# Token stage of a mixture-of-experts and ternary FFN kernel: gate matrix folded through the up projection, h in f16 halves, one scan for the places

### Which function is being tuned?

```python
# 2048 tokens (2 x 1024) of 256; 8 experts of 256 -> 1024 -> 256, two per token, capacity 1024
dg, db, ug, ub = (cond @ m for m in (down_gamma, down_beta, up_gamma, up_beta))
act = relu(x @ (down_project * dg + db))          # 256 -> 64
h = act @ (up_project * ug + ub) + x              # 64 -> 256
logits = h @ Wg                                   # 8 experts
gates = softmax(logits); idx1 = argmax; idx2 = argmax of the rest
w1, w2 = gate1 / (gate1 + gate2 + 1e-9), gate2 / (gate1 + gate2 + 1e-9)
p1 = cumsum(mask1) - mask1                        # place of a token in its expert's queue
p2 = cumsum(mask2) - mask2 + sum(mask1)
xe[idx, pos] = h (where pos < 1024)
ye = gelu(xe @ W1 + b1) @ W2 + b2
x = x + ye[idx1, pos1] * w1 + ye[idx2, pos2] * w2
U = (cond @ W_dec + b_dec)                        # (256 + 1) x 30 per batch, "u" below
y = x @ (U[:-1] @ V) + U[-1] @ V
x = x + bit_linear(silu(depthwise_conv(bit_linear(y, w1))), w2)   # ternary weights
```

### Which lines change?

The gate weights are appended to the down projection as 8 more columns (x @ Wg), and the up weights are multiplied with Wg once, so that one small product per tile on relu's output and x @ Wg gives the logits without h. The up projection runs later, as three f16 products of halves scaled by 256, two tiles to a bank in six banks; h is no longer transposed. The masks are laid out by expert, one scan along them and two products replace the shifted sums, and the softmax's shares skip one division. One-hots are laid out with the tile index innermost and have 16-bit operands. VectorE makes the low halves of h and of the first expert's weights, which GpSimd made; GpSimd makes the low half of relu's output. The products of the one-hots stand ahead of u's on TensorE. Four small loads take the place of four added blocks of rows at the head of GpSimd's queue. The copy of x to DRAM follows the last block of h, and the sums of the absolute ternary weights move into the expert loop. The expert's first product waits for half of its cut weights.

```diff
+        act_x = early[0:H + E, DC * T:DC * T + T]
+        w_down = a[:, 4 * P:4 * P + B * DC * (H + E)].rearrange("p (b c h) -> p b c h", b=B, c=DC)
...
+            pool.iota(counting, [[1, P], [0, NT]], base=0, channel_multiplier=0,
+                      allow_small_or_imprecise_dtypes=True).then_inc(constants_made, 1)
+            for k in range(4):
+                pool.dma_start(nothing[:, k, :], cond[:, 0:4]).then_inc(result_added[k % 2], 16)
+                pool.tensor_tensor(act_lo[:, blk], act_x[0:H, blk], act_hi[:, blk], ALU.subtract).then_inc(act_low_cut, 1)
-            for i in range(NT):
-                pool.wait_ge(h_high_cut, i + 1)
-                pool.tensor_tensor(h_cut[:, i, D:2 * D], h_tok[:, i, :], h_cut[:, i, 0:D], ALU.subtract).then_inc(h_low_cut, 1)
-            for k in range(4):
-                pool.indirect_dma_start(out=x2_rows, out_offset=bass.IndirectOffsetOnAxis(ap=spare_rows[:, k:k + 1].bitcast(U32), axis=0),
-                                        in_=x_sb[:, k, :], in_offset=None, compute_op=ALU.add).then_inc(result_added[k % 2], 16)
...
+                act.activation(act_x[0:H, blk], ps[0:H, 4, :], ACT.Relu).then_inc(relu_done, 1)
+                act.activation(act_hi[:, blk], ps[0:H, 4, :], ACT.Relu).then_inc(act_high_cut, 1)
+            def cut_h(j):
+                act.wait_ge(h_done, j + 1)
+                act.activation(h_cut[:, 2 * j:2 * j + 2, 0:D], h_tok[:, 2 * j:2 * j + 2, :], ACT.Copy).then_inc(h_high_cut, 1)
...
+            def make_h(j):
+                two = slice(2 * j, 2 * j + 2)
+                dve.wait_ge(up_summed, j + 1)
+                dve.scalar_tensor_tensor(out=h_tok[:, two, :], in0=up_bank(j), scalar=1.0 / W_SCALE, in1=x_sb[:, two, :],
+                                         op0=ALU.mult, op1=ALU.add).then_inc(h_done, 1)
+            dve.tensor_tensor_scan(out=so_far, data0=carry, data1=masks[:, :], initial=0.0,
+                                   op0=ALU.mult, op1=ALU.add).then_inc(masks_summed, 1)
+            make_h(0)
+            make_h(1)
...
+            for j in range(2, PAIRS):
+                make_h(j)
...
+            for j in range(PAIRS):
+                dve.tensor_tensor(h_cut[:, two, D:2 * D], h_tok[:, two, :], h_cut[:, two, 0:D], ALU.subtract).then_inc(h_low_cut, 1)
...
-                mark(dve.tensor_tensor(hot_lo[:, c, :, :], iota16[:, :].unsqueeze(1).to_broadcast([P, NT, P]),
-                                       lo_f[:, c, :].unsqueeze(2).to_broadcast([P, NT, P]), ALU.is_equal))
+                mark(dve.tensor_tensor(hot_lo[:, c, :, :], counting, lo16[:, c, :].unsqueeze(1).to_broadcast([P, P, NT]), ALU.is_equal))
+                link(dve.tensor_tensor(hot_tok[:, c, :, :], counting[:, 0:NS, :], hi16[:, c, :].unsqueeze(1).to_broadcast([P, NS, NT]), ALU.is_equal))
...
+            dve.wait_ge(w_high_cut, Q)
+            for step in range(Q // 2):
+                cut_lo(0, step)
...
+                for i in range(n * TPB, (n + 1) * TPB):
+                    ins = pe.matmul(ps[:, 7, 320 + i * E:320 + (i + 1) * E], act_x[:, i * P:(i + 1) * P], gate_up[:, i // TB, :], start=True, stop=True)
...
+                    for m, (g, w) in enumerate(((act_hi, w_up_hi), (act_hi, w_up_lo), (act_lo, w_up_hi))):
+                        ins = pe.matmul(up_bank(j)[:, t, :], g[:, i * P:(i + 1) * P], w[:, i // TB, :], start=(m == 0), stop=(m == 2))
...
+            pe.matmul(ps[:, 4, 0:2 * NT * E], not_before[:, :], masks[:, :], start=True, stop=False)
+            pe.matmul(ps[:, 4, 0:2 * NT * E], ones16[:, :], so_far, start=False, stop=True)
...
+            pe.wait_ge(b1_turned, 2)
             for c in range(2):
+                pe.wait_ge(one_hots_made, c + 1)
+                for i in range(NT):
+                    last = pe.matmul(ps[:, 7, 0:NS], hot_lo[:, c, :, i], hot_tok[:, c, :, i], start=(c + i == 0), stop=(c == 1 and i == NT - 1))
             last.then_inc(places_summed, 1)
...
             pe.wait_ge(wdec_in, 16)
             for n in range(NU // 4):
                 for q in range(4):
                     m = n * 4 + q
                     ins = pe.matmul(ps[32 * q:32 * (q + 1), n, 0:UN], cond32[:, :], wdec[:, m * UN:(m + 1) * UN], start=True, stop=True)
```

More of the change, by code:

```diff
@@ L89, in moe_bitnet_program @@
         ident16 = sb("ident16", [P, P], F16)
-        before = sb("before", [P, P], F16)
+        not_before = sb("not_before", [P, P], F16)
         ones16 = sb("ones16", [P, P], F16)
@@ L138, in moe_bitnet_program @@
         logit, logit2, eq, ranked, expd, shifted = (
-            route[:, n * NT * E:(n + 1) * NT * E].rearrange("p (i e) -> p i e", e=E) for n in range(6))
-        place_m = route[:, 6 * NT * E:8 * NT * E].rearrange("p (c i e) -> p c i e", c=2, e=E)
+            route[:, n * NT * E:(n + 1) * NT * E].rearrange("p (e i) -> p e i", e=E) for n in range(6))
+        place_masked = route[:, 6 * NT * E:8 * NT * E]
+        place_m = place_masked.rearrange("p (e c i) -> p c i e", c=2, e=E)
         top = sb("top", [P, 2, NT], F32)
         best = sb("best", [P, 2, NT], F32)
-        mask = sb("mask", [P, 2, NT, E], F16)
+        masks = sb("masks", [P, 2 * NT * E], F16)
+        mask = masks[:, :].rearrange("p (e c i) -> p c e i", c=2, e=E)
         gap = sb("gap", [P, NT], F32)
@@ L296, in moe_bitnet_program @@
         xT_half1 = sem("xT_half1")
+        w_up_turned = sem("w_up_turned")
+        w_upT_done = sem("w_upT_done")
+        gate_summed = sem("gate_summed")
+        gate_copied = sem("gate_copied")
+        gate_done = sem("gate_done")
+        x_gate_done = sem("x_gate_done")
+        act_high_cut = sem("act_high_cut")
+        act_low_cut = sem("act_low_cut")
+        w_up_high_cut = sem("w_up_high_cut")
+        w_up_low_cut = sem("w_up_low_cut")
+        masks_summed = sem("masks_summed")
         down_summed = sem("down_summed")
@@ L483, in _, with save_h @@
             sp.dma_start(bdecT[:, :, :], b_dec[0:D * K].rearrange("(c p k) -> p c k", c=DC, p=P)).then_inc(small_in, 16)
-            for n in range(NBLK):
-                sp.wait_ge(h_low_cut, TPB * (n + 1))
+            sp.wait_ge(tokens_in[0], 16)
+            sp.dma_start(h_rows[T:T + P, D:ROW], x_sb[:, 0, 0:2 * E]).then_inc(shares_out, 16)
+            sp.dma_start(x2_rows[T:T + P, :], x_sb[:, 0, :]).then_inc(x_rows_out, 16)
+            def save_h(n):
+                sp.wait_ge(h_low_cut, TPB // 2 * (n + 1))
                 sp.dma_start(h_by_tile[:, n * TPB:(n + 1) * TPB, 0:D],
                              h_cut[:, n * TPB:(n + 1) * TPB, :].bitcast(F32)).then_inc(h_rows_out, 16)
[L489 to L493, removed]
+            save_h(0)
+            sp.dma_start(h_rows[T:T + P, 0:D], h_cut[:, 0, :].bitcast(F32)).then_inc(h_rows_out, 16)
+            for n in range(1, NBLK - 1):
+                save_h(n)
             sp.wait_ge(shares_made, 2)
             sp.dma_start(h_by_tile[:, :, D:ROW], shares.rearrange("p i s e -> p i (s e)")).then_inc(shares_out, 16)
+            save_h(NBLK - 1)
+            sp.wait_ge(tokens_in[1], 16)
+            sp.wait_ge(tokens_in[2], 16)
+            sp.wait_ge(tokens_in[3], 16)
+            sp.dma_start(x2_by_tile, x_sb[:, :, :]).then_inc(x_rows_out, 16)
             sp.wait_ge(u_summed, 4)
@@ L715, in _ @@
             evac_x(2)
+            act.wait_ge(w_up_made, B)
+            act.activation(w_up_hi[:, :, :], w_up[:, :, :], ACT.Copy, scale=W_SCALE).then_inc(w_up_high_cut, 1)
+            act.wait_ge(w_up_turned, 1)
+            act.activation(w_upT.rearrange("p b c h -> p (b c h)"), ps[:, 5, 0:B * DC * H], ACT.Copy).then_inc(w_upT_done, 1)
             relu(1)
             evac_x(3)
+            act.wait_ge(gate_summed, 1)
+            act.activation(gate_up[0:H, :, :].rearrange("p b e -> p (b e)"), ps[0:H, 6, 0:B * E], ACT.Copy).then_inc(gate_done, 1)
             relu(2)
             relu(3)
[L720 to L723, removed]
+            act.wait_ge(expert_in[0], 32)
+            for step in range(Q):
                 cut_hi(0, step)
[L725 to L737, removed]
             act.wait_ge(logits_shifted, 2)
@@ L751, in _, with sum_bit_weights @@
             tern = h_cut[:, :, :].rearrange("p a b -> p (a b)")
-            act.wait_ge(bit_weights_in, 32)
-            act.wait_ge(h_rows_out, 16 * (NBLK + 1))
-            for m in range(2):
+            def sum_bit_weights(m):
+                act.wait_ge(bit_weights_in, 32)
+                act.wait_ge(h_rows_out, 16 * (NBLK + 1))
                 act.activation(tern[:, m * WN:(m + 1) * WN], bit_raw[:, m * WN:(m + 1) * WN], ACT.Abs,
@@ L790, in turn @@
                                             act.activation(b1_now[:, 1 - u, :], b1T[:, bass.ds(following * FC, FC)], ACT.Copy).then_inc(w_high_cut, 1)
+                                if u == 0:
+                                    with act.If(n * TE + half_j == 1):
+                                        sum_bit_weights(v)
                         if u == 0:
@@ L971, in _ @@
```

(116 more changed lines are left out.)

194 lines of the change are left out of this document (92 added, 102 removed).

### What did one profiled run look like?

The page is one execution under the profiler, slowest core; times in us unless marked ns, Lnnn a source line. Parts: engine busy times, 40 slices in busy tenths (PEclk is TensorE's granted clock), DMA queues, the critical chain, the costliest instruction groups (busy, mean ns, idle before and its releaser), DMA issues.

```text
span 420.7 us, 10739 instructions
## 1 busy us (share of the span) xinstructions
PE 334.4 (79%) x3231; PEld 258.5 (61%) x3232; DVE 274.4 (65%) x635; ACT 240.1 (57%) x516; POOL 144.2 (34%) x183
## 2 busy tenths in 40 slices
PE   4999972189999999989999999926988761866473
PEld 4367761188887998879887999923554320523353
DVE  2331169636776677656776666652676899779977
ACT  3246541336664576546664555543786998697262
POOL 2034624524545555454545555230000000451100
PEclk9995557579999999999999999985899997789588
DMA  7972158544562234522232222225000000012206
GB/s 216 416 239 84 51 221 259 109 140 132 148 151 50 55 97 102 136 56 51 40 51 49 41 43 47 38 25 199 2 2 0 0 0 1 2 51 75 76 0 199
DMA packets 29672, 38.44 MB, mean 91 GB/s; under 512 B 7958, under 2 KB 24918, under 8 KB 29398
## 3 DMA queue, kind: packets, MB, share of 16 engines
q1 hardware_dynamic: 21782, 26.94, 19.0%
q0 software_dynamic: 7872, 11.28, 14.4%
HBM read 24.25 MB, written 11.87 MB: 86 GB/s over the span
## 4 chain that ended last, share of the span: by engine, by line
PE 50%; DVE 21%; issue 12%; DMA 7%; ACT 5%; SPq 2%; POOLq 1%; DVEq 1%; POOL 0%; ACTq 0%
PE ps L1473 16%; PE ps L1457 13%; DVE peak L1237 3%; PE ps L1345 3%; DVE early L1256 3%; DMA x_rows<-early,row_of_result 3%; DMA early<-h_rows,row_now 3%; PE ps L1507 2%; PE ps L1354 2%; PE ps L1360 2%; PE ps L1337 2%; DVE early L1227 2%; PE ps L1540 2%; DVE early L1138 2%; DVE wdec L1227 1%
## 5 line engine op out<-in xcount | busy, mean ns | idle before, releaser
L778 ACT ACTIVATE early<-ps,b_now 128x128 f32<-128x128 f32 x256 | 79.9, 363 | 76.0 <-PE ps L1457 67.5
L1457 PE MATMUL ps<-early,w_area 128*128 128x128 f16 x1536 | 93.5, 222 | 5.7 <-issue 4.3
L1457 PEld LDWEIGHTS ps<-early,w_area 128*128 128x128 f16 x1536 | 89.2, 99 | 10.6 <-issue 8.3
L1473 PE MATMUL ps<-w_area,early 128*128 128x256 f16 x768 | 91.1, 273 | 1.2 <-DVE early L1140 0.6
L1473 PEld LDWEIGHTS ps<-w_area,early 128*128 128x128 f16 x768 | 71.7, 98 | 13.7 <-DVE early L1140 4.6
L623 POOL DMA_INDIRECT x_rows<-early,row_of_result x32 | 52.0, 1626 | 57.9 <-DVE early L1149 42.8
L1140 DVE TENSOR_TENSOR early<-early 128x256 f16<-128x256 f32 x128 | 54.5, 426 | 4.4
L1138 DVE CAST early<-early 128x256 f16<-128x256 f32 x128 | 40.3, 315 | 24.1 <-ACT early L778 23.6
L1540 PE MATMUL ps<-h_tok,w1qT 128*128 128x512 f16 x128 | 32.2, 403 | 19.9 <-DVE early L1229 13.7
L600 POOL DMA_INDIRECT early<-h_rows,row_now x32 | 32.4, 1011 | 24.8 <-POOL row_now L597 24.8
L1149 DVE SCALAR_TENSOR_TENSOR early<-ps,weight_now,peak 128x256 f32<-128x256 f32 x32 | 15.5, 484 | 35.8 <-PE ps L1473 35.8
(11 more groups left out here) (227 smaller groups left out, 522.2 us busy)
## 6 DMA issues: line engine op xcount, KB each, us to landing
w_area<-in_L_ffn_W_dram SPq DMA_DIRECT2D x8, 1024.0 KB, 5.4
wdec<-in_L_cond_W_dec_dram SPq DMA_DIRECT2D x1, 3855.0 KB, 17.2
x_sb<-in_x_dram SPq DMA_DIRECT2D x4, 512.0 KB, 4.9
h_rows<-h_cut SPq DMA_DIRECT2D x4, 512.0 KB, 3.0
x_rows<-x_sb SPq DMA_DIRECT2D x1, 2048.0 KB, 10.1
wdec<-in_L_ffn_w_dram SPq DMA_DIRECT2D x2, 1024.0 KB, 8.2
x_sb<-x_rows SPq DMA_DIRECT2D x8, 256.0 KB, 5.2
h_cut<-early POOLq DMA_DIRECT2D x8, 256.0 KB, 2.3
```

The costliest lines, as they stand in the source:

```text
L778: ins = act.activation(g32[v][:, f * P:(f + 1) * P], hidden(f), ACT.Gelu, bias=b1_now[:, u, f:f + 1], scale=1.0 / W_SCALE)
L1457: ins = pe.matmul(dst, w[u][:, c * F + f * P:c * F + (f + 1) * P], xgT[v][:, (part_x * DC + c) * P:(part_x * DC + c + 1) * P], start=(m == ...
L1473: ins = pe.matmul(ps[:, 4 + v, 0:D], g[v][:, f * P:(f + 1) * P], w[u][:, WN + f * D:WN + (f + 1) * D], start=(f == 0 and m == 0), stop=(f ...
```

### How long did it take before?

| | |
|---|---|
| median of 3 runs | 423.25 us (422.49 to 426.71) |
| the profiled execution | 422.41 us, its span 420.7 us, mean granted clock 0.882 |
| busy: TensorE, VectorE, ScalarE, GpSimd | 334.4, 274.4, 240.1, 144.2 us |
| TensorE busy in 30 to 50 us, granted clock | 20.0 us, 0.55 and 0.50 |
| TensorE busy in 70 to 80 us | 2.05 us |
| VectorE busy in 60 to 80 us | 18.18 us |

### Faster or slower?

Run time went down by 2.8%.

The changed kernel takes 411.85 us (median of 4 runs, 410.77 to 413.54), beside 423.0 us for the kernel before (4 runs). The ratio is 0.972, 95% interval 0.967 to 0.977. A second set on one chip gave 413.11 beside 424.55 us, 0.973 (0.966 to 0.981). The profiled execution took 413.54 us, its span is 411.7 us against 420.7 us, its mean granted clock 0.888 against 0.882.

What follows compares the result with a forecast made beforehand. The expert loop was taken as bound by TensorE and little changed; the change acts on the 85 us ahead of it. Sum: 423.3 - 10 (earlier, faster second gather) + 1 (absolute sums) = 414 us, range 405 to 420.

Steps and rivals of the forecast that it cites:

- The logits at about 28 us instead of 55: Ahead of the expert loop: logits need only four down projections and 16 small products, so stand 27 us earlier.
- VectorE gets 12 to 13 us more work ahead of the one-hots: VectorE before the one-hots: 16 tiles of h at 0.42 us each, plus GpSimd's 16 subtractions at about the same price.
- One-hots at half their price: VectorE's one-hots: 16-bit operands throughout may halve them from 2.28 us, giving back 4 us; end at 57 us instead of 75.
- u becomes the limit, gains only 3.5 us at its start, and its chain shortens by 5 us: Decoder product u behind the one-hots on TensorE starts at about 58 us; store, read, sum, second gather shorten with less traffic.
- The second gather at 76.5 us, landing one or two us faster: GpSimd's second gather, end of u's chain: issued 8.5 us earlier, one or two more gained as it lands faster.
- The absolute sums cost 0 to 2 us in the expert loop: Absolute sums of the last weights, twice 1.9 us on ScalarE, move into the expert loop and may cost 0 to 2 us.
- The way to the other side: Slower case: one-hots stay 2.3 us, u takes 7 us, chain keeps 20 us, second gather at 92 us; slower: 0.06.

### Why was the prediction right?

**The outcome.** 414 us was forecast (405 to 420), 411.85 us was measured. The main cause: the second tile of the expert loop starts 8.7 us earlier (84.77 against 93.47 us), and the rest of the kernel keeps this. It starts earlier because the one-hots come sooner, and with them VectorE's plan, for which the second gather had waited before, and the decoder product u queued behind the one-hots on TensorE. It is not the 20 us by which the table came sooner, since the second gather now waits for u to be stored, read back and summed: the sum is done at 73.81 us, the plan at 62.60 us. Two runs bear this out. Moving u's product, store and readback ahead of the one-hots and of the 2 MB token copy, with nothing else changed, took the ratio to the kernel before from 0.972 to 0.949, some 10 us more. Making the one-hots dear again with f32 operands added 3.5 us (416.59 against 413.11 us).

**The logits at about 28 us instead of 55.** Right: 28.71 us. Folding the gate weights through the up projection takes the walk of 16 tiles (up projection, two transposes, gate; half of it at a clock of 0.5) out of the way of the choices. This rests on the two traces; the fold was not run alone, and neither were the scan, the f16 up projection or the later sums.

**VectorE gets 12 to 13 us more work ahead of the one-hots.** Too high: the additions of h took 5.0 us (1.28 and 3.68) and the subtractions 4.9 us, 9.9 together. The price per tile came from instructions of one tile, 0.42 us; those of two tiles take 0.61 us, so 0.31 a tile. That moving the subtractions to VectorE is a net price was wrong as well: put back on GpSimd they gave nothing (413.57 us, a ratio of 0.969 against 0.972), since VectorE's small operations then took up to 1.19 us instead of 0.19.

**One-hots at half their price.** Right: 2.28 us became 1.22, and went back to 2.28 with f32 operands in the same layout. The Trainium skill, page "VectorE: DVE Perf Modes", section "Mode 2×_1P — pack two bf16 into one 32-bit read", asks for 16-bit operands with step one and leaves the mode open to operations with two sources; the trace agrees on the width in both directions (2.28 and 1.22 us), and no run tests the step alone. The one-hots were done at 53.6 us where 57 was said. Their products on TensorE, which the sum had left at their price, went from 1.01 to 2.17 us a set at the same clock of 0.50, with the tile index now innermost in what they read.

**u becomes the limit, gains only 3.5 us at its start, and its chain shortens by 5 us.** Right in substance for the changed kernel: the start gained 5.8 us, as the one-hots came 3.4 us sooner than estimated, but u's product then took 5.50 us instead of 3.49, at a granted clock of 0.62 instead of 0.97. The sum had left it at the price of the higher level, and lost 2.0 us there. That the start, 2.3 us too late in the estimate, and this term nearly cancel is luck. From the end of u to the second gather it was 20.0 us and is 15.6, so 4.4 shorter. These 20 us were not u's chain alone: in the kernel before VectorE's plan came last, at 81.18 us against 80.84 us for the sum of u. Of the 4.4 us, 1.9 lie between readback and gather, where this wait for the plan is gone. The reason given, less traffic, holds for the other 2.5 us: 1.95 came from SyncE, which had stood in the issue of the ternary weights while the token copy was still under way (2.90 us, now 0.95), and 0.5 from the store itself (7.8 us instead of 8.3). The four added blocks, put back alone, made the store 2 us longer (9.8 us), but not the kernel (412.48 us, a ratio of 0.968 against 0.972).

**The second gather at 76.5 us, landing one or two us faster.** Right: 76.87 us, and from issue to the turning of its rows 3.0 us instead of 5.3. One term was missing: TensorE had paused for 2.7 us before these rows, and the next 24 products ran mostly at the lower level (a granted clock of 0.60 instead of 1.00), 4.38 us instead of 2.79; 1.6 us of the 10.5 gained were lost there.

**The absolute sums cost 0 to 2 us in the expert loop.** They cost nothing that shows: from the second tile to the ternary stage 225.2 us against 225.6. The sum had allowed 1 us for them and nothing for the 1.6 us above, so these two misses nearly cancel as well.

**The way to the other side: one-hots at 2.3 us that end near 65 us, and about 430 us in all.** Its own terms give 61 us for the end, 57 and the 4 us not given back. The run with f32 operands took this way: the one-hots took 2.28 us and ended at 57.0 us, u took 4.73 us and not 7, and the kernel 416.59 us.

### What carries over to other kernels?

When one engine's serial part is cut by 20 us, look for what is queued behind it in program order on the others; here an independent product and a 60 KB round trip through DRAM, standing behind one-hots and behind 4 MB in one queue, held back half of the gain, and moving them ahead gave some 10 us more. Price merged instructions by a row of the merged width, and price TensorE's work at the clock that the new schedule will leave it, which here was lower where the change opened gaps (u's product at 0.62 behind 11.4 us of idling). When a layout is changed for VectorE's sake, look at who else reads it: TensorE's products of these one-hots went from 1.01 to 2.17 us. Work moved to GpSimd is only free if VectorE's operations beside it do not wait for it.

### What did the runs show of the hardware?

**Some of VectorE's operations wait until GpSimd's instruction is through.** Beside GpSimd's subtractions of 1.12 us, six of VectorE's operations of 0.17 to 0.29 us took 0.79 to 1.19 us, each to within 0.15 us of the end of one of these subtractions, among them one with a single input in SBUF (slot_hi, 1.06 us). The additions of h, whose first input lies in PSUM, kept their 0.61 us each, and a reduction its 0.35 us. GpSimd's eight subtractions were all of one length. The Trainium skill, page "SBUF — State Buffer", section "🔬 SBUF: two separate sides", describes the pair of ports that both share as an exclusive lock held for a whole instruction; VectorE's rows agree.

**The clock after a pause.** The 48 first-layer products of the first tile ran mostly at the lower level in both kernels (5.24 us at 0.53 before, 5.29 us at 0.52 after). Behind them TensorE pauses for the second gather's rows. The first 24 second-layer products then took 4.38, 4.31, 4.46 and 4.17 us where it had paused 2.7, 3.3, 2.4 and 2.7 us (the changed kernel, u's product first, subtractions on GpSimd, f32 one-hots), and 2.79 us after pauses of 1.12 us (the kernel before) and 1.02 us (the added blocks back).

**Where executions of one kernel differ.** The profiled execution with u stored first had gained 9.3 us at the last expert tile (251.81 against 261.08 us), but only 5.5 us at the ternary stage (304.43 against 309.93). In between, the windows of the changed kernel and of that run, counted from the first turned tokens, are:

```profile
277.40:287.00 9.60, 8.67 (x28) 4.41 (x28) 1.60 (x6) 3.67 (x6) 0.00 (x0) 0.50 0.47 166
287.00:291.00 4.00, 4.00 (x22) 2.44 (x21) 2.80 (x11) 2.12 (x4) 0.00 (x0) 0.80 0.01 2
291.00:310.00 19.00, 16.07 (x114) 9.99 (x114) 13.80 (x52) 15.38 (x27) 0.00 (x0) 1.00 0.00 1
```

```profile
268.20:277.80 9.60, 8.74 (x28) 4.38 (x28) 1.67 (x7) 3.60 (x6) 0.00 (x0) 0.50 0.45 162
277.80:281.80 4.00, 4.00 (x17) 2.64 (x16) 2.19 (x8) 1.98 (x3) 0.00 (x0) 0.50 0.00 2
281.80:300.80 19.00, 17.86 (x99) 10.49 (x99) 11.87 (x44) 13.50 (x23) 0.00 (x0) 0.79 0.00 1
```

Up to there both do the same work at clock 0.50; then one is granted 0.80 and the other 0.50. By these windows the low level lasts until 11 us after the first turned tokens in the one and until 22 us in the other, some 10 us longer, which costs 3.8 us. The execution with the added blocks back that was profiled (417.54 us, the others 411.41 to 412.57) shows the same: three rounds of token projections at 2.07 us where the changed kernel has one. What decides when the clock rises is not settled by these runs; a few us between single executions of this kernel mean no more than that.
